# PSUM banks for the message array and its transposed copies in the degree-weighted aggregation of a four-layer graph network

**Profiler page.** The page is one execution under the profiler, slowest core; times in us unless marked ns, Lnnn a source line. Parts: engine busy times, 40 slices in busy tenths (PEclk is TensorE's granted clock), DMA queues, the critical chain, the costliest instruction groups (busy, mean ns, idle before and its releaser), DMA issues.

```text
span 2892.9 us, 23263 instructions
## 1 busy us (share of the span) xinstructions
PE 975.6 (34%) x5708; PEld 694.8 (24%) x5708; DVE 1707.5 (59%) x3570; ACT 470.3 (16%) x959; POOL 1947.0 (67%) x1964
## 2 busy tenths in 40 slices
PE   0430000011164576777653333333211123333331
PEld 0420000011164444444432222222111012211111
DVE  4100000255566377777778888888788856666663
ACT  0210000000044133323312111111211101111110
POOL 4777777777702777777717775777677436777775
PEclk9975555555577677777765555555555556666665
DMA  5940000010012011111102221222122100000000
GB/s 114 259 158 12 2 2 2 9 15 13 14 17 59 21 40 40 40 40 40 26 14 68 62 62 56 62 61 62 54 44 43 35 13 7 8 7 7 7 7 7
DMA packets 186235, 116.40 MB, mean 40 GB/s; under 512 B 135201, under 2 KB 165746, under 8 KB 186161
## 3 DMA queue, kind: packets, MB, share of 16 engines
q1 hardware_dynamic: 123441, 91.04, 11.0%
q0 software_dynamic: 62720, 24.55, 5.3%
HBM read 71.94 MB, written 48.78 MB: 42 GB/s over the span
## 4 chain that ended last, share of the span: by engine, by line
POOL 35%; DVE 23%; issue 20%; DVEq 8%; PE 7%; ACT 3%; DMA 2%; SPq 1%; POOLq 0%; ACTq 0%; PEld 0%; PEldq 0%
POOL Z L406 18%; DVEq L677 8%; POOL aug L431 6%; POOL P L406 6%; POOL out L461 5%; PE banks L1233 3%; DVE msg L966 2%; DVE turned_ L791 2%; DVE msg L812 1%; PE bank L1208 1%; DVE blk L796 1%; DVE wide L959 1%; DVE carry L803 1%; PE banks L1208 1%; DVE banks L1010 1%
## 5 line engine op out<-in xcount | busy, mean ns | idle before, releaser
L406 POOL DMA_INDIRECT P<-tab_o,i_safe x392 | 381.6, 973 | 150.6 <-issue 122.0
L406 POOL DMA_INDIRECT Z<-tab_b,i_ptr x196 | 201.6, 1028 | 186.9 <-DMA tab_b<-Z 123.0
L406 POOL DMA_INDIRECT Z<-tab_o,i_ptr x196 | 206.9, 1056 | 110.4 <-issue 59.2
L406 POOL DMA_INDIRECT P<-tab_r,i_safe x196 | 191.3, 976 | 124.3 <-DMA tab_r<-Z 63.3
L847 DVE TENSOR_TENSOR sw<-scal,Z 128x14 f32 (+1 forms) x14 | 2.6, 184 | 458.2 <-DMA Z<-aug,i_src 458.2
L461 POOL DMA_INDIRECT out<-P,i_out x196 | 191.5, 977 | 88.8 <-issue 60.2
L406 POOL DMA_INDIRECT Z<-x,i_dst x196 | 186.6, 952 | 94.6 <-issue 63.2
L406 POOL DMA_INDIRECT Z<-aug,i_src x196 | 201.7, 1029 | 63.1 <-issue 61.1
L1194 PE MATMUL banks<-wide 128*32 128x33 f32 x784 | 45.8, 244 | 584.1 <-DVE wide L868 584.1
L406 POOL DMA_INDIRECT Z<-tab_b,i_home x196 | 194.8, 994 | 59.7 <-issue 59.7
L431 POOL DMA_INDIRECT aug<-trow,i_aug x196 | 190.7, 973 | 61.1 <-issue 61.1
(11 more groups left out here) (232 smaller groups left out, 3067.1 us busy)
## 6 DMA issues: line engine op xcount, KB each, us to landing
aug<-wide SPq DMA_DIRECT2D x31, 450.0 KB, 3.6
dx<-x SPq DMA_DIRECT2D x40, 320.0 KB, 3.0
out<-wide SPq DMA_DIRECT2D x40, 320.0 KB, 2.2
wide<-x SPq DMA_DIRECT2D x31, 400.0 KB
wide<-etype SPq DMA_DIRECT2D x13, 896.0 KB, 4.6
tab_o<-P SPq DMA_DIRECT2D x28, 224.0 KB, 2.0
P<-tab_o,i_safe POOLq DMA_INDIRECT x392, 2.3
Z<-x,i_dst POOLq DMA_INDIRECT x196
```

Source lines behind the costliest of these rows:

```text
L406: nc.gpsimd.indirect_dma_start(to(t), None, table, bass.IndirectOffsetOnAxis(ap=index[:, c, t:t + 1], axis=0), bounds_check=limit, oob_is_ ...
```

**Old kernel.**

- Median of three runs: 2891.62 us (2890.44 to 2892.75)
- The profiled execution's own time: 2894.71 us
- Its span in the profile: 2892.9 us
- Busy: GpSimd (POOL): 1947.0 us, 67% of the span
- Busy: VectorE (DVE): 1707.5 us, 59%
- Busy: TensorE (PE): 975.6 us, 34%
- Busy: ScalarE (ACT): 470.3 us, 16%
- Chain that ended last, GpSimd's share: 35%, and 20% "issue"

**Task.**

```python
def _gcn_conv(x, src, dst, ew, W, b):
    loop = jnp.arange(n)
    s, d = jnp.concatenate([src, loop]), jnp.concatenate([dst, loop])
    w = jnp.concatenate([ew, jnp.ones(n)])
    deg = segment_sum(w, d, n)
    dinv = jnp.where(deg > 0, rsqrt(deg), 0.0)
    norm = dinv[s] * w * dinv[d]
    out = segment_sum((x @ W)[s] * norm[:, None], d, n)
    return out + b
x = _layernorm(x + relu(_batchnorm(_gcn_conv(...))))
x = _layernorm(x + relational_layer(x))        # 86 relations, 16 bases
x = _layernorm(x + three_propagations(x))      # clip(0.9 * agg + 0.1 * y, 0, 1)
x = _layernorm(x + tensor_product_layer(x))
```

**Modification.** In `a_round` the message array becomes the view `am` of PSUM bank 0, and its transposed copy and the scan's result become views of banks 1 and 2. The functions of the transposed sum take these arrays as arguments, with the SBUF arrays as defaults. `msg2`, the masks `cont` and `pref`, and the small arrays of the carries stay in SBUF. After the change the transpose back reads bank 1 and writes bank 0.

```diff
-            def sum_in_blocks(c):
-                v.transpose(fm, flat(msg))
+            def sum_in_blocks(c, m=msg, fm=fm, fs=fs):
+                v.transpose(fm, flat(m))
                 settle()
                 v.tensor_tensor_scan(fs, two(cont, c), fm, 0.0, ALU.mult, ALU.add)
                 settle()
 
-            def sum_over_blocks(c):
+            def sum_over_blocks(c, fs=fs):
...
-            def sum_out(c):
+            def sum_out(c, m=msg, fo=fo, fs=fs):
                 for h in range(2):
                     e = slice(h * BLOCK, (h + 1) * BLOCK)
                     v.scalar_tensor_tensor(fo[:, e], two(pref, c)[:, e], carry[:, h:h + 1], fs[:, e], ALU.mult, ALU.add)
                 settle()
-                v.transpose(flat(agg), fo)
+                v.transpose(flat(m), fo)
                 settle()
...
+            am = bank[0][:, 0:PT * D].rearrange("p (t f) -> p t f", f=D)
+            afm, afs = (bank[k][:, 0:2 * BLOCK] for k in (1, 2))
...
-                    v.tensor_tensor(msg[:, :, :], chunk(Z, c, SRC, DST), over(sw[:, :]), ALU.mult)
+                    v.tensor_tensor(am, chunk(Z, c, SRC, DST), over(sw[:, :]), ALU.mult)
                     v.tensor_tensor(lost[:, 0], lost[:, 0], lost[:, 1], ALU.mult)
                     settle()
-                    v.tensor_tensor(msg[:, :, :], msg[:, :, :], msg2[:, :, :], ALU.add)
+                    v.tensor_tensor(am, am, msg2[:, :, :], ALU.add)
                     v.tensor_tensor(col(i_safe, c), lost[:, 0], extra(c, 0), ALU.add)
                     settle()
-                    sum_runs(c)
-                    v.tensor_tensor(msg2[:, :, :], agg[:, :, :], over(col(dinv, c)), ALU.mult)
+                    sum_in_blocks(c, am, afm, afs)
+                    sum_over_blocks(c, afs)
+                    sum_out(c, am, afm, afs)
+                    v.tensor_tensor(msg2[:, :, :], am, over(col(dinv, c)), ALU.mult)
```

**Estimate beforehand.** GpSimd's 196 gathers were taken to bound the stage. Freeing them from the add and scan saves 13.4 us, less 1 us given back, so about 12.5 us: 2879 us, range 2873.5 to 2886.

**Outcome.** New time over old: 0.9963, so close to no change.

The median went from 2892.03 us (2888.82 to 2898.72, nine runs) to 2882.28 us (2877.28 to 2886.02, nine runs). The ratio is 0.9963, with a 95% interval of 0.9952 to 0.9974, so the kernel is faster by 7.5 to 13.9 us. The profiled execution after took 2878.84 us, with a span of 2877.1 us; it lies at the fast end of its runs, so the two spans are not subtracted here. Behind the last gather's start, where all but the last pair's chain is the same code, the traces of this document differ by several us (2091.8 to 2097.6 us to the end of the span).

A forecast was written before the change was run, and what follows sets the result against it.

The forecast's parts named there:

- What bounds the stage: Aggregation over `aug` rows: GpSimd's 196 gathers set the pace, 201.7 us plus 63.1 us between; VectorE idles 458.2 us.
- The mechanism: In `a_round`, operations with two SBUF sources (add, scan) block GpSimd's gathers until they end; one PSUM source frees them.
- a gather that starts alone: Unheld gather takes 0.94 us, against 1.27 started during the add and 1.73 inside the scan.
- about 12 should have the collisions, so 13.4 us: Add and scan holds, 1.1 us a pair, removed in about 12 of 14 pairs: 13.4 us; ceiling 17.5 us.
- Given back: Products at the round's head and tail, wholly in SBUF, may hit gathers more often: 1 us back.
- The last pair and what follows: Last pair's chain in PSUM even within 1 us; next stages and the end move about 12.5 us earlier.

**Why the prediction was right, and which term was too large.**

The kernel became faster because two VectorE operations of each pair, the add of the two message arrays and the scan that sums runs of equal targets, no longer hold up GpSimd's gathers: those took 192.0 us in all where they had taken 201.7. The forecast was 2879 us, about 12.5 us less than before; measured were 2882.28 us, 9.75 us less.

**What bounds the stage: right.** The prediction said that GpSimd's 196 gathers set the pace and that VectorE's own durations hardly matter. After the change VectorE waited 443.4 us for the gathers, where it had waited 458.2, and the gathers' own busy time fell from 201.7 to 192.0 us. The transposes became slower in PSUM (666 ns where they took 645), and that cost nothing.

**The mechanism: right, and the main cause of the gain.** The prediction read from the trace that a gather which starts inside a VectorE operation with two SBUF sources is held until that operation ends, and that a source in PSUM frees it. With only the scan's source in PSUM, gathers that started 0.1 us into the scan took 0.95 us where they had taken 1.73, and the kernel gained 7.5 us (4.9 to 10.1). With only the scan's result in PSUM they took 1.72 us and the time was the same (ratio 0.9998). So for the scan it is the place of its sources that counts, not its kind and not where it writes. For the add the changed kernel's own trace shows the same: nine gathers started in it with 0.44 to 0.46 us left and took 0.94 to 0.95 us, where such gathers had taken 1.25 to 1.27. As a rule for all VectorE operations the reading was too narrow: a plain copy with one source in SBUF held gathers as well. The Trainium skill's page "SBUF — State Buffer", in the section "Who interferes with whom", states that a VectorE instruction with two SBUF inputs contends with a GpSimd instruction that reads SBUF, because the second input comes through the interface that the two share. The traces agree: 1.73 us against 0.95 us, by the scan's source alone. The prediction's 0.94 us for "a gather that starts alone" was read from a gather of the relation stage that started inside an operation with one source in PSUM. The figure holds all the same: in the stage itself, before the change, 110 gathers started inside no VectorE operation and their median was 0.945 us.

**Mis-sized: "about 12 should have the collisions, so 13.4 us".** The prediction took the two holds of one pair, 0.33 and 0.79 us, and gave them to 12 of the 14 pairs. In the trace before, counted from 0.940 us, the add held 9 gathers, for 2.9 us, and the scan 13, of which only 9 lost 0.79 us and the others 0.2 to 0.33, for 8.0 us. Together that is 10.9 us, not 13.4. One pair stood for all of them where the whole stage could have been summed.

**Given back: about right.** The prediction allowed 1 us for operations that stay in SBUF. Those at the head of a pair (the products ahead of the add) and at its tail (all behind the transpose back) held gathers for 5.6 us before and for 7.1 us after, 1.5 us more. With 10.9 us removed that leaves 9.4; the gathers' busy time fell by 9.7 us and the stage by 9.8.

**The last pair and what follows: right.** The prediction took the last pair's chain as even. From the last gather's start to the batch-statistics products of that pair it took 13.3 us before (797.30 to 810.62) and 13.5 us after (785.29 to 798.74). It also expected the next stages to begin as much earlier; the median moved by 9.75 us beside the stage's 9.8.

**What the prediction did not see: the two holds hang together.** It added them as if each went by its own PSUM source. With the message array alone in PSUM and the scan left over SBUF, the scan's holds fell from 8.0 to 1.0 us: the freed add lets the next gather start ahead of the scan. That kernel gained 6.9 us (4.0 to 9.8). So each half of the change alone brings most of the gain, and the halves don't add up: in the traces the stage became 7.0 and 7.5 us shorter by one alone, and 9.8 us by both. The prediction's way of adding would have given the add alone 4 us (12 times 0.33). Even with everything in SBUF, one extra copy of 0.14 us ahead of the scan cut its holds to 1.8 us, and the kernel gained 8.1 us (5.2 to 11.0), of which its one trace shows 4.0 us in the stage. In the changed kernel both work: of the 13 gathers that start inside the scan, nine do so only in its last 0.1 us, and the other four, with 0.42 to 0.94 us of it left, still take 0.94 to 0.95 us.

**What to carry to other kernels.**

When GpSimd's indirect gathers set the pace of a stage, look in the timeline for those longer than the median, and at the VectorE operation in which each of them starts: where it is an add or a scan of two SBUF arrays, putting one of its two sources into PSUM frees them, and putting its result there does nothing. Sum such holds over the whole stage before forecasting, for they depend on the order of starts to a tenth of a microsecond, and a hold that goes in one place moves every later start into or out of another. Where the order repeats from round to round, moving an operation by 0.2 us can be worth much of what changing its memory is: here the times moved by 8.1 us beside 7.5 us for the scan's source in PSUM, though in the traces the stage became only 4.0 us shorter beside 7.5.

**What the runs showed of the hardware that had not been expected.**

**To a product, only a gather's start is exposed.** The timeline of the kernel before, a pair in the middle of the stage:

```profile
637.11 0.65 DVE L812 STREAM_TRANSPOSE msg<-turned_ 128x448 f32<-128x448 f32 x1
637.42 0.95 POOL L406 DMA_INDIRECT Z<-aug,i_src  x1 [0.30 <-issue]
637.90 0.63 DVE L861 TENSOR_TENSOR msg<-msg,dinv 128x448 f32<-128x448 f32 x1
638.67 0.94 POOL L406 DMA_INDIRECT Z<-aug,i_src  x1 [0.30 <-issue]
...
639.32 0.51 DVE L866 COPY wide<-Z 128x448 f32 x1
```

The transpose has one source, in SBUF, and a gather that started inside it took 0.95 us. The product at 637.90, with two SBUF sources, lay inside the gather, and neither lost anything: 0.63 us is that product's mean, and all 13 of these products that began inside a gather took 0.62 or 0.63 us. The Trainium skill's page "SBUF — State Buffer", section "SBUF: two separate sides", says of a VectorE operation with two SBUF inputs and a GpSimd operation that reads SBUF that whichever starts first gets the shared pair for the whole instruction and the other fully blocks. For products that holds one way only here: the gather was held by the product that had begun, and a product that began inside a gather was not held, so the measurement decides. Copies within SBUF were held too: `L866`, which began 0.65 us into its gather, took 0.51 us, where it took 0.39 us in the last pair with no gather beside it.

**A hold is a little shorter than what the operation has left.** In the kernel before, a gather that started with 0.45 us of the add left took 0.33 us longer, one with 0.97 us of the scan left 0.79 us longer: 0.12 and 0.18 us less than what was left.

**A plain fp32 copy holds gathers too.** The copy of the results to `P` has one source and took 0.39 us for 448 elements, where the product of the same size took 0.63 us; the gather that started 0.1 us into it, in the changed kernel, took 1.12 us. In the kernel before, one gather that started 0.1 us ahead of that copy took 1.20 us:

```profile
772.30 1.20 POOL L406 DMA_INDIRECT Z<-aug,i_src  x1 [0.30 <-issue]
772.40 0.39 DVE L863 COPY P<-msg 128x448 f32 x1 [0.26 <-issue]
```

The reading "two SBUF sources" was thus too narrow, and so is "starts inside the operation" for copies. Copies cost 1.5 us after the change where they had cost 0.3.
